# State-space stage: the own-step term as a seventh level, step sizes multiplied into the turned x by VectorE, both normalisations and the last placement on ScalarE

## What was changed

- A new round `own_level` ahead of level 0 multiplies Bt by Ct for each head and chunk (64 columns), and VectorE's `place_own` copies the diagonal of it into SD. `products`, `weights` and `weight_skip` go; the skip path becomes D times xs, on ScalarE.
- Bt is no longer multiplied by the step sizes on GpSimd (`scale_inputs`, with `dtb` copied by ScalarE). VectorE multiplies them into x as it moves the turned x from PSUM to SBUF (`turned_steps`), in place of ScalarE's copy.
- Both normalisations are ScalarE activations with scale and bias; VectorE negates the means, GpSimd multiplies them by the inverse deviation.
- ScalarE does the last level's placement (eight copies without a mask) and the convolution's fourth tap; VectorE does three taps. BT has a tile of its own instead of that of x_pad.
- TensorE's order: the next batch's rows are turned behind level 3, directly followed by the raw step sizes, and x's projections stand behind levels 4 and 5; the filler matmuls are five per batch instead of seven.

```diff
...
             def convolve(n, half):
-                for k in range(TAPS):
+                for k in range(TAPS - 1):
                     for j in range(2 * half, 2 * half + 2):
                         if k == 0:
                             eng.wait_ge(moved, front(n, X) + j + 1)
-                            ve.tensor_scalar(xs[:, j, :], x_pad[:, j, 0:T], w["conv_w"][:, j * TAPS:j * TAPS + 1],
-                                             None, ALU.mult).then_inc(conv, 1)
                         else:
-                            eng.wait_ge(conv, n * 16 + half * 8 + (k - 1) * 2 + j % 2 + 1)
-                            ve.scalar_tensor_tensor(xs[:, j, :], x_pad[:, j, k:k + T],
-                                                    w["conv_w"][:, j * TAPS + k:j * TAPS + k + 1], xs[:, j, :],
-                                                    ALU.mult, ALU.add).then_inc(conv, 1)
+                            eng.wait_ge(conv, n * 12 + half * 6 + (k - 1) * 2 + j % 2 + 1)
+                        ve.scalar_tensor_tensor(xs[:, j, :], x_pad[:, j, k:k + T],
+                                                w["conv_w"][:, j * TAPS + k:j * TAPS + k + 1], xs[:, j, :],
+                                                ALU.mult, ALU.add).then_inc(conv, 1)
 
...
+            def place_own(i, k):
+                mask = w["masks"][:, LEVELS * 32:LEVELS * 32 + DS].bitcast(mybir.dt.uint32)
+                mask = mask.unsqueeze(1).to_broadcast([P, 8, DS])
+                wait_apart(g, eng, l_psum, i * ROUNDS + k + 1)
+                for b in range(2):
+                    ve.copy_predicated(SD[:, b, 2 * k:2 * k + 2, :, :].rearrange("p a q m -> p (a q) m"), mask,
+                                       psL[2 * k + b][:, :].rearrange("p (a m) -> p a m", a=8)).then_inc(placed, 1)
+
+            def negate(n):
+
+                eng.wait_ge(a.moments, n * TT + TT)
+                if not (isinstance(n, int) and n == 0):
+                    eng.wait_ge(shift_ready, n)
+                ve.tensor_scalar(minus_in[:, :], a.mv[:, :, 0], -1.0, None, ALU.mult).then_inc(minus_ready, 1)
+
...
+            def turned_steps(i, t):
+
+                eng.wait_ge(xt_psum, i * TT + t + 1)
+                dt = small["dt"][:, t * HS:(t + 1) * HS].unsqueeze(2).to_broadcast([P, HS, DS])
+                ve.tensor_tensor(xt[:, t, :].rearrange("p (h d) -> p h d", d=DS),
+                                 psA[t % 2][:, :].rearrange("p (h d) -> p h d", d=DS), dt, ALU.mult).then_inc(xt_ready, 1)
...
             def body(i, before, more):
                 for k in range(2):
                     update(i, 0, k)
+                    place_own(i, k)
                 for L in range(1, LEVELS + 1):
                     for k in range(2):
                         update(i, L, k)
-                        place(i, L - 1, k)
+                        if L < LEVELS:
+                            place(i, L - 1, k)
                     if before and L == 1:
                         eng.wait_ge(moved, own(i - 1, MOVES))
                         z.statistics(eng, i - 1, source, moved, 0)
-                    if before and L == 2:
-                        z.normalise(eng, i - 1, source)
-                    if more and L == 3:
+                        negate_out(i - 1)
+                    if more and L == 2:
                         a.statistics(eng, i + 1)
-                    if more and L == 4:
-                        a.normalise(eng, i + 1)
-                if more:
-                    step_sizes(i + 1)
+                        negate(i + 1)
+                    if L in (2, 3):
+                        turned_steps(i, 2 * L - 4)
+                        turned_steps(i, 2 * L - 3)
+                    if more and L == 5:
+                        step_sizes(i + 1)
...
-            def scale_inputs(n):
-                for p in range(NPAIR):
-                    eng.wait_ge(dtb_ready, n * NPAIR + p + 1)
-                    eng.wait_ge(moved, front(n, B) + p + 1)
-                    gp.tensor_tensor(Bt[:, p, :], Bt[:, p, :], dtb[:, p % 2, :], ALU.mult).then_inc(b_scaled, 1)
-
-            def products(n):
-                for p in range(NPAIR):
-                    eng.wait_ge(b_scaled, n * NPAIR + p + 1)
-                    eng.wait_ge(moved, front(n, C) + p + 1)
-                    gp.tensor_tensor(prod[:, p, :], Bt[:, p, :], Ct[:, p, :], ALU.mult).then_inc(prod_ready, 1)
+            def shift(n):
+                eng.wait_ge(minus_ready, n + 1)
+                eng.wait_ge(a.rstd, n + 1)
+                gp.tensor_tensor(shift_in[:, :], minus_in[:, :], a.rs[:, :], ALU.mult).then_inc(shift_ready, 1)
...
             def body(i, before, more):
                 for L in range(1, LEVELS + 1):
                     for k in range(2):
                         update(i, L, k)
                     if before and L == 1:
                         z.invert(eng, i - 1)
+                        shift_of_output(i - 1)
+                    if more and L == 2:
+                        a.gpsimd(eng, i + 1)
+                        shift(i + 1)
                     if before and L == 3:
                         z.add(eng, i - 1, 0, 2)
-                    if more and L == 3:
-                        a.gpsimd(eng, i + 1)
                     if before and L == 4:
                         z.add(eng, i - 1, 2, TT)
-                    if L >= 5:
-                        weight_skip(i, 2 * (L - 5))
...
-                if more:
-                    scale_inputs(i + 1)
...
-                if more:
-                    products(i + 1)
...
-            def inputs(n):
+            def normalise(n):
+
+                eng.wait_ge(shift_ready, n + 1)
+                if not (isinstance(n, int) and n == 0):
+                    eng.wait_ge(a.turned, n)
+                for t in range(TT):
+                    sc.activation(a.xn[:, t:t + 1, :], a.x_tile(n, t), ACT.Identity, scale=a.rs[:, t:t + 1],
+                                  bias=shift_in[:, t:t + 1]).then_inc(a.xn_ready, 1)
+
+            def normalise_output(n):
+
+                eng.wait_ge(shift_out_ready, n + 1)
+                for t in range(TT):
+                    sc.activation(o[:, t, :], o[:, t, :], ACT.Identity, scale=z.rs[:, t:t + 1],
+                                  bias=shift_out[:, t:t + 1]).then_inc(z.normed, 1)
+
+            def inner(n, j):
+                ps = take(front(n, X + j), X + j)
+                sc.copy(x_pad[:, j, TAPS - 1:], ps[:, :])
+                sc.activation(xs[:, j, :], ps[:, :], ACT.Copy,
+                              scale=w["conv_w"][:, j * TAPS + TAPS - 1:j * TAPS + TAPS]).then_inc(moved, 1)
+
+            def inputs(n, i=None):
                 S = small
+                inner(n, 0)
                 eng.wait_ge(dt_chain, n * 11 + 2)
                 sc.activation(S["u"][:, :], S["absv"][:, :], ACT.Exp, scale=-1.0).then_inc(dt_act, 1)
-                sc.copy(Bt[:, 0, :], take(front(n, B), B)[:, :]).then_inc(moved, 1)
+                inner(n, 1)
                 eng.wait_ge(dt_chain, n * 11 + 3)
                 sc.activation(S["ln"][:, :], S["w1"][:, :], ACT.Ln).then_inc(dt_act, 1)
-                for p in range(1, NPAIR):
+                if i is not None:
+                    place_last(i)
+                inner(n, 2)
+                inner(n, 3)
+                if i is not None:
...
                 for p in range(NPAIR):
                     ps = take(front(n, DTB + p), DTB + p)
-                    if p >= 2:
-                        eng.wait_ge(b_scaled, n * NPAIR + p - 1)
-                    sc.copy(dtb[:, p % 2, :], ps[:, :]).then_inc(dtb_ready, 1)
                     sc.activation(dA[:, p, :], ps[:, :], ACT.Exp, scale=negA[:, p:p + 1]).then_inc(moved, 1)
-                for j in range(NPAIR):
-                    sc.copy(x_pad[:, j, TAPS - 1:], take(front(n, X + j), X + j)[:, :]).then_inc(moved, 1)
                 for p in range(NPAIR):
...
-            def body(i, more):
+            def place_last(i):
+                m = 1 << (LEVELS - 1)
+                for k in range(2):
+                    wait_apart(g, eng, l_psum, i * ROUNDS + 2 * LEVELS + k + 1)
+                    for b in range(2):
+                        for r in (slice(0, m), slice(DS, DS + m)):
+                            ins = sc.copy(SD[r, b, 2 * k:2 * k + 2, :, m:].rearrange("p a q m -> p (a q) m"),
+                                          psL[2 * k + b][r, 0:256].rearrange("p (a m) -> p a m", a=8))
+                        ins.then_inc(placed_last, 1)
...
                     sc.activation(gate[:, p, :], take(own(i, Z + p), Z + p)[:, :], ACT.Silu).then_inc(moved, 1)
                 for p in range(NPAIR):
-                    sc.activation(skip[:, p, :], take(own(i, G + p), G + p)[:, :], ACT.Identity,
-                                  bias=w["D"][:, p:p + 1]).then_inc(moved, 1)
-                for t in range(TT):
```

(188 more changed lines are left out.)

11 lines of the change are left out of this document (3 added, 8 removed).

## What the kernel has to compute

```python
def _ssm_forward(x, W_in, conv_w, conv_b, A_log, D, dt_bias, W_out):
    # n = 8 heads, s = 64 states, HEADDIM = 64, d = 512
    proj = x @ W_in.T
    x_inner, z = proj[..., :d], proj[..., d:2 * d]
    bc_dt = proj[..., 2 * d:].reshape(B, L, n, 2 * s + 1)
    B_proj, C_proj, dt_proj = bc_dt[..., :s], bc_dt[..., s:2 * s], bc_dt[..., 2 * s]
    xc = causal_depthwise_conv4(x_inner, conv_w) + conv_b
    x_heads = silu(xc).reshape(B, L, n, HEADDIM)
    dt = softplus(dt_proj + dt_bias)
    dA = exp(-exp(A_log) * dt)
    dB = B_proj * dt[..., None]
    # scan over the L = 512 steps
    #   h = dA_t * h + dB_t outer x_t;   y_t = C_t . h
    y_heads = scan(...) + D[None, None, :, None] * x_heads
    y = y_heads.reshape(B, L, d) * silu(z)
    return y @ W_out.T
```

## Baseline

| what | value |
|---|---|
| measured time, median of 3 | 2430.94 us |
| the profiled execution's own time | 2432.34 us |
| its span | 2430.6 us |
| PE, PEld busy | 2169.0 us (89%), 1482.5 us (61%) |
| DVE busy | 1713.8 us (71%) |
| ACT busy | 1057.4 us (44%) |
| POOL busy | 959.3 us (39%) |
| first and last start of a level matmul (L1581) | 466.5 us, 1069.8 us |

### Profiler output for the unedited kernel

One profiled execution on the slowest core, in us unless ns is written; L12 is line 12 of the kernel. 1 busy time (PEld: TensorE's weight loads), 2 busy tenths in 40 slices (PEclk: granted clock), 3 DMA queues, 4 the chain that ended last, 5 costly groups with the idle time before them and its releaser, 6 DMA issues. The chain is left out here.

```text
span 2430.6 us, 55136 instructions
## 1 busy us (share of the span) xinstructions
PE 2169.0 (89%) x20914; PEld 1482.5 (61%) x20914; DVE 1713.8 (71%) x3759; ACT 1057.4 (44%) x1655; POOL 959.3 (39%) x845
## 2 busy tenths in 40 slices
PE   6998787899999999988889999969899999989995
PEld 4776676466656666666644544537567667666663
DVE  3666777577977787777868878769755555556887
ACT  3444554344344434424456666645333333333331
POOL 0122132455645564562312223223566555550111
PEclk9998898899999999999989999979999999999998
DMA  4000000000000000000000000010100000000000
GB/s 132 1 0 27 25 0 14 1 2 3 3 2 2 2 3 2 2 3 22 8 6 1 0 0 0 1 39 1 35 1 0 0 0 0 0 1 9 17 17 26
DMA packets 21602, 24.88 MB, mean 10 GB/s; under 512 B 3648, under 2 KB 20032, under 8 KB 21184
## 3 DMA queue, kind: packets, MB, share of 16 engines
q1 hardware_dynamic: 21440, 22.50, 2.9%
HBM read 18.30 MB, written 4.19 MB: 9 GB/s over the span
## 5 line engine op out<-in xcount | busy, mean ns | idle before, releaser
L2003 DVE TENSOR_SCALAR l_wts<-l_psS,l_k_norm 128x384 f32<-128x384 f32 (+3 forms) x512 | 242.9, 544 | 73.2 <-PE l_psS L2254 72.6
L205 POOL TENSOR_TENSOR out_rs<-out_ve,minus_half 128x4 f32<-128x4 f32 x64 | 70.4, 1100 | 483.2 <-DVE out_ve L190 483.2
L1520 PE MATMUL l_psT<-l_xnT,arena 128*128 128x512 f32 x512 | 234.3, 606 | 0.0
L2508 POOL TENSOR_TENSOR l_kv_lo<-l_kv,l_kv_hi 128x1024 fp32r<-128x1024 f32 x64 | 151.8, 2378 | 119.9 <-ACT l_kv_hi L2557 119.8
L124 POOL TENSOR_TENSOR in_rs<-in_ve,minus_half 128x4 f32<-128x4 f32 x64 | 72.9, 1139 | 289.3 <-DVE in_ve L111 289.1
L2143 ACT ACTIVATE l_wts<-l_wts,l_decay 128x1280 f32<-128x1280 f32 x128 | 166.2, 1359 | 6.8 <-DVE l_wts L2003 6.7
L1520 PEld LDWEIGHTS l_psT<-l_xnT,arena 128*128 128x128 f32 x512 | 95.3, 192 | 107.2 <-issue 93.9
L2068 POOL TENSOR_SCALAR_AFFINE_SELECT l_wts<-l_wts 128x512 f32<-128x512 f32 (+1 forms) x96 | 72.9, 789 | 184.9 <-ACT l_wts L2143 184.9
L212 POOL TENSOR_TENSOR x<-x,l_out_y 128x256 f32 (+1 forms) x172 | 129.2, 780 | 29.4 <-DVE l_out_y L196 29.4
L1581 PEld LDWEIGHTS l_psL<-l_Ct,l_Bt 64*64 64x64 f32 x6144 | 101.8, 136 | 54.2 <-issue 49.9
L2557 ACT CAST l_kv_hi<-l_kv 128x1024 fp32r<-128x1024 f32 x64 | 67.0, 1046 | 150.4 <-DVE l_kv L2432 150.1
(11 more groups left out here) (311 smaller groups left out, 5360.4 us busy)
## 6 DMA issues: line engine op xcount, KB each, us to landing
x<-x_dram SPq DMA_DIRECT2D x8, 512.0 KB, 7.0
arena<-l_W_dram SPq DMA_DIRECT2D x4, 1024.0 KB, 8.5
out_dram<-x SPq DMA_DIRECT2D x8, 512.0 KB, 2.9
arena<-l_W_in_dram SPq DMA_DIRECT2D x1, 2056.0 KB, 7.9
arena<-l_W_V_dram SPq DMA_DIRECT2D x1, 1024.0 KB, 5.1
arena<-l_W_O_dram SPq DMA_DIRECT2D x1, 1024.0 KB, 7.5
arena<-l_Wq_dram SPq DMA_DIRECT2D x2, 256.0 KB, 3.7
arena<-l_Wk_dram SPq DMA_DIRECT2D x2, 256.0 KB, 3.9
```

The lines of the kernel that those rows point to most:

```text
L1520: mm = te.matmul(ps[:, :], w["W_in"][:, c, cols:cols + P], xnT[:, c, 1:T + 1], start=c == 0, stop=c == EC - 1)
L2003: ins = ve.tensor_scalar(wts[:, f, 4 * par + k, cols(t)], psS[n % RING][:, T_COL[t][0] - first:T_COL[t][0] - first + T_COL[t][1]], k_norm[ ...
L2508: nc.gpsimd.tensor_tensor(kv_lo[t % 3][:, half, :, :], kv[n % 2][:, :, :], kv_hi[t % 3][:, half, :, :].bitcast(F32), ALU.subtract).then_in ...
```

## Timing with the edit

New time over old: 1.0189, so slower.

The changed kernel takes 2476.39 us (median of 4 runs, 2474.24 to 2479.19) against 2430.94 us before: ratio 1.0189, 95% interval 1.0171 to 1.0207. It is 45.5 us slower; the forecast was 2414 us. Its profiled execution has a span of 2477.3 us.

What follows compares the result with a forecast made beforehand. TensorE was taken to bound the stage. Per batch, -3.4 us of work plus 2.3 us of idle gave about -1.1, -9 us over eight; with -8 us at the start, -17 us together: 2414 us, range 2388 to 2438 us.

Steps and rivals of the forecast that it cites:

- Work of TensorE: TensorE per batch: same-head products (4.0 us) and two fillers (1.9 us) go, own-step level adds 2.3 to 2.9; net about -3.4 us.
- The waits: TensorE in levels 2 and 3, at the raw steps and turned-x banks: idle 6 to 8 us a batch instead of 4.7.
- GpSimd's powers: Levels 2 and 3: TensorE waits for GpSimd, which still has its powers to do; no separate size given.
- the forecast -1.1 us a batch: Whole batch: -3.4 us of TensorE work plus 2.3 us more idle time, about -9 us over eight batches.
- The slower side: Level chain with seven rounds and fewer fillers leaves TensorE idle 10 us a batch: 2438 us; chance of slower 0.16.
- pushes the chain of updates back by about 6 us: Own placement ahead of level 0 delays the updates by about 6 us, estimated from the level's PE time and two gates.
- uses up one gate filler: Ahead of level 0, the own placement takes one gate filler, part of why much of the gain is returned.
- Time saved at the start: First batch no longer waits for GpSimd's scaling and products before its first level: about -8 us once.
- The length of a batch: 560 us hold 448 projection instructions, 64 per batch, so a batch was taken as 80 us.

## Review

### Why the prediction was wrong

The main cause: the change took independent TensorE work out of the middle levels of the state-space stage. Ahead of level 2 (counted from 0) 1.09 us of it is left where 3.70 us stood, ahead of level 3 1.09 us (at the high clock) where 1.98 us stood. TensorE then waited there for the updates of VectorE and GpSimd, and behind those waits its granted clock was at 0.50 for 17 to 20 us of each batch, where it had been there for 3.5 us. The same work took 6.4 us a batch longer by that. Two runs show it from both sides. With five filler matmuls (which write a bank that is not read) added in those waits the changed kernel went from 2476.4 to 2452.0 us. With only the same-head matmuls of the kernel before, which stood between the levels, cut from 512 to 8 columns, it went from 2431.6 to 2453.8 us though TensorE had some 2.7 us a batch less to do at the high clock.

A batch grew by 6.96 us. Seen from TensorE, by its groups of instructions in one batch of each kernel:

| term | us per batch |
|---|---|
| work gone: same-head matmuls 4.0, two fillers 1.7 | -5.7 |
| own-step level | +2.4 |
| the same work at another clock, low clock of the kernel before taken off (projections 1.9, levels 2.7, raw steps 1.6, turned x 0.9, turned rows 0.9, turned Bt -1.6) | +6.4 |
| the rest of TensorE's busy time, as what is left of the 3.83 us | +0.7 |
| idle: 8.17 instead of 5.04 | +3.1 |

- **Work of TensorE: right.** A net 3.4 us a batch less was forecast, 3.3 us was measured.
- **The waits: right in place, nearly in size.** The forecast named waits for GpSimd at levels 2 and 3, for VectorE at the turned-x banks, and for two ScalarE copies before the raw steps, and 6 to 8 us of idle time a batch. The trace has 0.74 and 0.58 us at level 2, 1.05 us at the turning of x, 0.67 us at level 3, 1.03 us before the raw steps, and 8.17 us in all. Of these, 0.95 us is a wait it did not name: the output product now waits for GpSimd's last gate products (0.95 to 1.28 us in the six whole batches). In the code x's projections used to stand between the chunk states and the inter-chunk matmuls and no longer do, so TensorE comes to the output product sooner; that this is the reason was not tested. The forecast also gave GpSimd's powers as a reason for the wait at level 3. In the trace such a power (1.01 us) does stand ahead of that update, and 1.81 us of waiting for VectorE's statistics ahead of the power, against 0.16 us before. VectorE's turned x, too, is moved only behind these statistics. No run moved the statistics back, so how much of the waits this order makes is open.
- **The step that failed: pricing those waits as idle time alone.** All durations of the sum were taken at the high clock. The waits brought the clock down, and what followed ran at 3.64 us instead of 2.23 us a level. That term, +6.4 us a batch net of the smaller dip before, was missing; it turns the forecast -1.1 us a batch into a loss of 5.3 us, and 0.8 us more idle time than forecast (3.1 instead of 2.3 us) and the 0.7 us of the table add the rest. The slower side was given 2438 us, from idle time alone, and so was too near as well. The Trainium skill, page "TensorE: Matmul & The Clock Gate", section "A second HAM failure mode: psum-queue depth-cycling", tells of a bfloat16 kernel whose frequent short idle times between groups of matmuls let the clock swing between its two levels. The trace of this float32 kernel agrees: the waits right ahead of the fall are 0.74, 0.58 and 1.05 us.
- **The own-step level as the cause of the waits: its work no, its place open.** The forecast said that its placement pushes the chain of updates back by about 6 us and that it uses up one gate filler. With the own-step level and its placement left out but for 4 of 64 products the kernel took 2457.9 us. That is about the level's own 2.3 us a batch; the waits (1.37 us at level 3) and the low clock stayed, so its work does not cause them. The used-up filler is in the trace, as the 1.09 us ahead of level 2 where 3.70 us stood. No run put the gates back behind the levels.
- **The turned x on VectorE: not the main cause.** Moved by ScalarE again, without the factor of the step sizes, the kernel still took 2472.4 us.
- **Time saved at the start: right in kind, a little less.** 8 us was forecast, from a first batch that no longer waits for GpSimd's scaling and products. The levels' first matmul (now of the own-step level) started at 460.6 instead of 466.5 us, 5.9 us earlier; by the first output product (544.7 against 543.4 us) the slower batch had used that up.
- **The length of a batch** was read as 80 us from a count in a window; by the distance of output products it is 81.9 us. It did not matter to the sum.

The clock is not all of it. With eight filler matmuls added in the waits instead of five, the kernel took 2455.0 us, not told apart from the 2452.0 us with five, and its batches that ran wholly at the full clock took 84.1 us. So 4.7 of the 7.0 us came back and 2.2 us did not. This does not divide the 7.0 us between the clock and the rest: the eight fillers are 8.1 us of work, while idle time fell only from 8.17 to 4.81 us, so part of them is added time. In what remains are the own-step level (2.4 us of work) and the wait at the output product, still 1.3 us. How the 2.2 us divide was not taken apart further.

### What to carry to other kernels

Matmuls that stand between dependent rounds are cover for the other engines' updates, and here they held the clock: taking some out of a stretch in which the engines that feed the rounds are already the limit can yield no time, and here cost more than the work was worth. Moving such matmuls one round earlier can take the cover from a later round, too: the trace shows it ahead of level 2, though no run tested it by itself. Before counting such a saving, look in the trace at what TensorE would do in its place, and price the work behind a new wait at the low clock too. Where useful work can't be moved there, a filler matmul that only writes an unread bank is worth trying, but here fillers gave back only about half of the loss (24 of 45 us).

### What the runs showed of the hardware

- Behind three waits of 0.58, 0.74 and 1.05 us the granted clock fell from 1.00 to 0.50; and it stayed there through 10 us (760 to 770 us) in which TensorE was busy all the time.
- Half the clock does not double everything: a level went from 2.23 to 3.64 us (1.63 times).
- The same program with eight fillers ran some batches at 1.00 throughout and some with a brief fall, 84.1 and 86 us, within one execution.
- A matmul cut from 512 to 8 columns does not become free: four instructions of it went from 1.98 to 0.61 us at the high clock.
